# Two transformer layers in one program: new instruction lists for every engine, with tile 0 centred ahead of tile 1's statistics and zero products ahead of the wait for the identity

## Chip, cores and metric

The program runs on one Trainium2 chip, on its 8 cores at once; each core works on one sequence of the batch and none talks to another. The metric is the device time in microseconds of the slowest core. Cores 0 to 3 lie on one die, 4 to 7 on the other.

## What is computed

The input is x, 8 sequences of 256 tokens with 512 features. Four blocks follow one another, each on the normalised x and added to it:

```
x = x + attn_a(layernorm(x))     # causal over all 256 tokens
x = x + ffn(layernorm(x))        # base product + bias + low-rank experts
x = x + attn_b(layernorm(x))     # the same with weights of its own
x = x + ffn(layernorm(x))        # the same weights as before
```

Attention has 32 heads of 16 with 8 key-value heads, rotary positions, softmax, and an output product. The ffn block is x @ base_w.T + base_b, plus twice the sum over the 2 best of 8 experts (top 2 of the gate logits, weighed by their softmax) of a rank-16 product A, B.

## The kernel before

A core holds its 256 tokens as two tiles of 128. A "tile" s in the lists is one of four pairs of layer and half of the tokens: 0 and 1 are the two halves in the first layer (attention and ffn), 2 and 3 the same in the second. For each s the steps are: statistics, aggregate, centring (`a_stats`, `a_aggr`, `a_xn`, VectorE), reciprocal deviation (`a_rstd`, GpSimd), transposes by a product with the identity (`a_t`, TensorE), high part by a copy on ScalarE (`a_hi`) and low part as the difference on VectorE (`a_lo`). A product of tokens and weights is three products of high and low parts (`split_product`). Projections are `q` (4 chunks) and `kv` (2 halves); then rotary terms (`q_cs`, `k_cs`, `q_add`, `k_add`, VectorE), transposes (`q_ts`, `k_t`) and their copies (`qts`, `k_op`, ScalarE). `scores` are computed to find row maxima (`mx`, VectorE, 24 in all, two per scores group); the maxima enter the queries as a further column, which are transposed again (`q_tl`, `qtl`), and `logits` gives the shifted scores, transposed; `exp` (ScalarE), `causal` (GpSimd) and the value product `pv` follow, then `pv_copy`, `pv_t`, `heads`, `h_t`, `h_hi`, `h_lo`, the output product `o` and its addition `attn_x`. The ffn block has the same kind of front (`f_...`), `gate`, the chain from `gate_sum` to `gate_low` on VectorE, `base`, `low_t`, `low_copy`, `low_rank` and `ffn_x`.

Weights come as 21 blocks w0 to w20 (0 to 3 projections, 4 to 7 output, 8 gate, 9 to 12 base, 13 to 20 projections and output of the second layer), loaded by SyncE's queue one after another into eight landing places. Block k + 8 takes the place of block k, so its load waits for the low part of block k. ScalarE makes the high part (`w_hi`), VectorE the low part of w0 to w5, GpSimd of the others (`w_lo`).

The order of the work is written out by hand: each engine has one list of calls which it executes in that order, and each call first waits on semaphores for what it reads and for the bank of the accumulator that it overwrites. `ORDER` holds for each kind of step the order in which it occurs, from which the waited-for counts are taken (`nth`). The last number or numbers of a call are banks (0 to 7), what follows them is what must be done before the bank may be overwritten, and `fill` is a number of products of zeros that TensorE does before it waits for its operands. Such a zero product is two matmul instructions in the profile, as fp32 products of this kind are.

The lines that the change touches by itself, besides the lists:

```
def a_t(s, h, t, *free, fill=0):
    w.wait_ge(S["c_iden"], 16)
    ready(t, free, fill)
    w.wait_ge(S["a_xn"], nth("a_xn", s))
```

## Time and profile before

| | us |
|---|---|
| median of 3 runs | 148.39 |
| lowest, highest | 148.31, 149.55 |
| the profiled execution | 149.1 |
| its slowest core's span (core 3) | 147.6 |
| its fastest core's span (core 6) | 144.0 |
| TensorE busy on core 3 | 126.3 (86%) |
| VectorE, ScalarE, GpSimd busy | 87.0, 64.8, 54.5 |

The span is from a core's first to its last instruction in the profiled execution. All timelines of the rows are of core 3 where no other core is named. Matmul ends are modelled, so the busy time of TensorE overstates its work; the starts are what is read. The granted clock is a share of 2.4 GHz.

### The profile page before, as it was taken

How to read it: one execution, taken by the hardware profiler on the slowest of the kernel's cores; microseconds unless marked ns; L12 is line 12 of the kernel's file. 1: busy time of each engine (PE TensorE's matmuls, PEld its weight loads, DVE VectorE, ACT ScalarE, POOL GpSimd, SP SyncE). 2: the span in 40 equal slices, each digit the busy share in tenths (PEclk: the TensorE clock that was granted, in tenths of full speed). 3: DMA queues.
4: the chain of work that ended last, by engine and by line, in shares of the span. 5: the costliest groups of instructions: out<-in, count | busy, mean ns of one | idle time of the engine just before them, and what ended most of it. 6: DMA issues, size and time to landing. Idle time of an engine off the chain costs nothing.

```text
span 147.6 us, 2771 instructions; the slowest of 8 cores (144.0 to 147.6 us)
## 1 busy us (share of the span) xinstructions
PE 126.3 (86%) x888; PEld 82.5 (56%) x888; DVE 87.0 (59%) x182; ACT 64.8 (44%) x113; POOL 54.5 (37%) x60
## 2 busy tenths in 40 slices
...
PEclk9999998888559999999999999999999999999998
...
GB/s 102 221 296 261 100 243 302 293 152 0 0 144 2 0 0 7 0 0 0 0 4 2 0 0 0 4 0 2 0 4 0 0 0 4 0 2 0 61 11 71
DMA packets 4861, 8.44 MB, mean 57 GB/s; under 512 B 496, under 2 KB 1776, under 8 KB 4848
## 3 DMA queue, kind: packets, MB, share of 16 engines
...
## 4 chain that ended last, share of the span: by engine, by line
PE 60%; DVE 20%; issue 9%; ACT 6%; DMA 2%; DVEq 1%; SPq 0%; ACTq 0%
PE PP L280 49%; DVE QE L733 6%; PE PP L336 4%; PE PP L285 4%; ACT PT L569 3%; DMA iden<-in_iden 2%; DVE Rs L232 2%; DVE Rc L223 2%; PE PP L402 2%; DVE QE L721 2%; DVE TL L663 1%; ACT QTs L499 1%; DVE st L619 1%; DVE X L814 1%; ACT TH L499 1%
## 5 line engine op out<-in xcount | busy, mean ns | idle before, releaser
L733 DVE TENSOR_REDUCE QE<-PP 128x4 f32<-128x1024 f32 (+1 forms) x24 | 28.3, 1220 | 12.0 <-PE PP L280 11.8
L569 ACT ACTIVATE PT<-PP 128x1024 f32<-128x1024 f32 x24 | 23.5, 1023 | 11.7 <-PE PP L280 11.7
L876 POOL TENSOR_SCALAR_AFFINE_SELECT PT<-PT 128x1024 f32<-128x1024 f32 x16 | 17.4, 1102 | 25.2 <-ACT PT L569 25.2
L280 PE MATMUL PP<-idle 128*128 128x256 f32 x44 | 13.5, 456 | 7.7 <-DMA iden<-in_iden 4.8
L499 ACT ACTIVATE TH<-PP 128x256 fp32r<-128x256 f32 x24 | 8.5, 385 | 24.8 <-PE PP L285 24.7
L663 DVE TENSOR_TENSOR TL<-PP,TH 128x256 fp32r<-128x256 f32 x24 | 9.6, 420 | 14.2 <-ACT TH L499 14.2
L280 PE MATMUL PP<-KT,QTs 29*128 29x128 f32 (+1 forms) x256 | 15.1, 368 | 2.3 <-DVE QE L733 1.1
L280 PEld LDWEIGHTS PP<-idle 128*128 128x128 f32 x44 | 9.7, 232 | 10.3 <-issue 8.7
L280 PE MATMUL PP<-QTl,KT 17*128 17x512 f32 x96 | 14.7, 681 | 0.2 <-DVE TL L663 0.2
L280 PEld LDWEIGHTS PP<-KT,QTs 29*128 29x128 f32 x256 | 11.0, 203 | 6.8 <-issue 6.7
L280 PE MATMUL PP<-PT,V 128*32 128x512 f32 x96 | 13.7, 642 | 1.0 <-ACT PT L569 0.8
L336 PE MATMUL PP<-iden,QE 128*128 128x128 f32 x64 | 10.5, 300 | 2.7 <-DVE QE L721 1.6
L336 PEld LDWEIGHTS PP<-iden,QE 128*128 128x128 f32 x64 | 7.6, 150 | 8.7 <-issue 8.5
L209 POOL TENSOR_TENSOR WOl<-Land,WOh 128x512 fp32r<-128x512 f32 x6 | 9.4, 1582 | 7.7 <-ACT WOh L499 7.7
L863 POOL TENSOR_SCALAR ve<-mv 128x1 f32<-128x1 f32 x8 | 3.2, 401 | 24.0 <-DVE mv L636 24.0
L280 PE MATMUL PP<-WQh,TH 128*128 128x512 f32 (+1 forms) x32 | 11.8, 368 | 0.0
L280 PE MATMUL PP<-WQh,TL 128*128 128x512 f32 (+1 forms) x32 | 10.9, 340 | 0.0
L280 PE MATMUL PP<-WQl,TH 128*128 128x512 f32 (+1 forms) x32 | 10.9, 340 | 0.0
L619 DVE BATCH_NORM_STATS2 st<-X 128x6 f32<-128x512 f32 x8 | 5.5, 693 | 8.2 <-DMA X<-in_x 7.7
L883 POOL TENSOR_TENSOR X<-X,bias 128x512 f32<-128x512 f32 x4 | 5.1, 1274 | 12.9 <-DVE XN L647 12.9
L285 PEld LDWEIGHTS PP<-iden,XN 128*128 128x128 f32 x48 | 5.4, 141 | 7.5 <-issue 6.6
L285 PE MATMUL PP<-iden,XN 128*128 128x128 f32 x48 | 8.2, 280 | 1.6 <-DVE XN L647 1.4
...
## 6 DMA issues: line engine op xcount, KB each, us to landing
...
```

The costliest lines, as they stand in the source:

```text
L209: e.tensor_tensor(chunks[k][2], landing(k), chunks[k][1].bitcast(F32), ALU.subtract).then_inc(S[low_kind(k)], 1)
L280: return e.matmul(o, lhs, rhs, start=start, stop=stop, skip_group_check=True)
L285: ins = e.transpose(bank(t)[:, P * k:P * k + P], x, iden[:, :])
L336: ins = e.transpose(bank(t)[:, P * j:P * j + P], QE[:, s % 2, G, j, :, :].rearrange("p c d -> p (c d)"), iden[:, :])
L499: return e.activation(dst, src, ACT.Copy)
L569: e.activation(PT[:, r, :], two(t), ACT.Exp, scale=HD ** -0.5).then_inc(S["exp"], 1)
L619: e.bn_stats(st6[:, f, i, :], X[:, i, :]).then_inc(S[c + "_stats"], 1)
L663: e.tensor_tensor(TL[:, s % 2, rows, :].rearrange("p k t -> p (k t)"), bank(t)[:, 0:256], TH[:, s % 2, rows, :].rearrange("p k t -> p (k t ...
L733: e.tensor_reduce(dst, src, AX.X, ALU.max).then_inc(S["mx"], 1)
L863: e.tensor_scalar(ve[:, f, i:i + 1], mv[:, f, i, 1:2], EPS, None, ALU.add).then_inc(S[c + "_eps"], 1)
L876: e.affine_select(out=blk, in_=blk, compare_op=ALU.is_ge, fill=0.0, base=0, pattern=[[0, 8], [1, P]], channel_multiplier=-1).then_inc(S["c ...
L883: e.tensor_tensor(x, x, bias[:, :], ALU.add).then_inc(S["bias_x"], 1)
```

## The change

In `a_t` the wait for the identity now stands behind the zero products. On VectorE tile 0 is centred, its two low parts and the low part of w0 are done before tile 1's statistics. TensorE does five zero products in place of nine ahead of the first transpose, begins the first product after tile 0's transposes, and tile 1's transposes stand behind it. Beyond the head all lists are new: the order of tile 1's score groups, of weight copies on ScalarE and low parts on GpSimd, of tile 2's attention relative to tile 3's projections, of the last ffn blocks, and most banks. The number of steps of each kind is the same; the zero products are 17 in place of 22. The diff, cut to its core:

```diff
-    "a_t": "01 00 10 11 20 21 30 31",
+    "a_t": "01 00 10 11 21 20 30 31",
-    "scores": "000 010 111 110 100 101 200 210 300 311 301 310",
+    "scores": "000 010 111 101 110 100 200 210 311 300 301 310",
-    "w_hi": "00 01 02 03 04 05 06 08 09 07 11 10 12 13 14 15 16 19 18 20 17",
-    "w_lo_dve": "00 01 02 03 05 04",
-    "w_lo_pool": "06 08 07 09 10 13 12 14 15 11 16 19 17 20 18",
+    "w_hi": "00 01 02 03 04 05 06 07 08 09 10 11 12 13 15 14 16 19 17 18 20",
+    "w_lo_dve": "00 01 02 03 04 05",
+    "w_lo_pool": "06 08 07 11 10 13 14 15 12 16 09 19 20 17 18",
-            store(2, 0); store(2, 1); store(3, 0); store(3, 1)
+            store(2, 1); store(2, 0); store(3, 1); store(3, 0)
             def a_t(s, h, t, *free, fill=0):
+                ready(t, free, fill)
                 w.wait_ge(S["c_iden"], 16)
-                ready(t, free, fill)
                 w.wait_ge(S["a_xn"], nth("a_xn", s))
-            a_t(0, 1, 0, fill=9); a_t(0, 0, 1); a_t(1, 0, 2); a_t(1, 1, 3); q(0, 0, 3, ("a_lo", "11"), fill=3)
-            q(1, 0, 2); kv(0, 0, 1, fill=1); q(0, 1, 3); q(0, 2, 3); kv(0, 1, 1); q(0, 3, 3); q(1, 1, 2); kv(1, 0, 0)
-            q(1, 2, 2); kv(1, 1, 0); q(1, 3, 2); k_t(0, 3, ("q_cs", "0"))
-            q_ts(0, 0, 1, ("k_cs", "0"), ("v_copy", "0")); q_ts(0, 1, 4)
-            scores(0, 0, 0, 6, 0, ("k_cs", "1"), ("v_copy", "1"), ("qts", "00"))
...
-            logits(0, 1, 0, 4, 2, ("qtl", "01"), ("exp", "0001")); pv(0, 0, 0, 0, 0, 1, ("mx", "1100")); q_tl(1, 1, 1)
...
-            low_rank(0, 0, 1); o(1, 0, 0, ("h_lo", "11")); o(1, 1, 0); o(1, 2, 0); a_t(2, 0, 1, ("ffn_x", "01"))
-            o(1, 3, 0); a_t(2, 1, 4, ("h_lo", "10")); kv(2, 0, 5, ("low_copy", "0"), fill=4)
...
-            logits(2, 0, 0, 2, 6, ("qtl", "20"), ("mx", "2101")); q_tl(2, 1, 5, ("k_op", "3"))
-            q_ts(3, 1, 4, ("q_cs", "3"), fill=2); q_ts(3, 0, 6, ("exp", "2001")); logits(2, 1, 0, 0, 2, ("mx", "2100"))
-            scores(3, 0, 0, 4, 6, ("qts", "30"), ("qtl", "21")); pv(2, 0, 0, 2, 2, 3, ("exp", "2101"))
-            scores(3, 1, 1, 0, 6, ("exp", "2100"), ("mx", "3001")); pv_t(2, 0, 2, ("pv_copy", "20"))
...
-            o(3, 1, 3); h_t(3, 1, 2, ("heads", "31")); base(2, 1, 0); o(3, 2, 3); o(3, 3, 3)
-            low_t(2, 2, ("h_lo", "31")); base(2, 2, 0); base(2, 3, 0); f_t(3, 0, 1, ("gate_sum", "2"))
-            f_t(3, 1, 3, ("attn_x", "3")); low_rank(2, 1, 0); low_rank(2, 0, 0); gate(3, 0, 1, ("f_lo", "30"))
-            base(3, 0, 2, ("low_copy", "2")); gate(3, 1, 1); base(3, 1, 2); base(3, 2, 2); base(3, 3, 2)
-            low_t(3, 3, ("f_lo", "31")); low_rank(3, 0, 2); low_rank(3, 1, 2)
+            a_t(0, 1, 0, fill=5); a_t(0, 0, 1); q(0, 0, 1, ("a_lo", "00"), fill=2); a_t(1, 0, 0, fill=4); a_t(1, 1, 2)
+            q(0, 1, 1); kv(0, 0, 3); q(0, 2, 1); kv(1, 0, 0, ("a_lo", "10")); q(0, 3, 1); kv(0, 1, 3); q(1, 0, 4)
+            kv(1, 1, 0); q(1, 1, 4); q(1, 2, 4); q(1, 3, 4); k_t(0, 5); q_ts(0, 0, 0, ("k_cs", "1"), ("v_copy", "1"))
+            k_t(1, 1, ("q_cs", "0")); q_ts(0, 1, 3); scores(0, 0, 0, 6, 4, ("q_cs", "1"), ("k_op", "0"), fill=1)
+            scores(0, 1, 0, 0, 2, ("qts", "01"), ("k_op", "1"), ("a_lo", "11")); q_ts(1, 0, 4, ("mx", "0001"))
...
+            scores(1, 0, 1, 2, 4, ("exp", "0001"), ("mx", "1110"))
+            logits(0, 1, 0, 0, 6, ("qtl", "01"), ("exp", "0000")); pv(0, 0, 0, 2, 1, 0, ("mx", "1010"), fill=1)
...
+            low_t(0, 7); base(0, 3, 3); pv_t(1, 0, 6, ("pv_copy", "10")); low_rank(0, 1, 3); low_rank(0, 0, 3)
+            h_t(1, 0, 2, ("h_lo", "11")); o(1, 0, 2, ("h_lo", "10")); o(1, 1, 2); a_t(2, 1, 3, ("ffn_x", "00"))
+            a_t(2, 0, 6, ("heads", "10")); o(1, 2, 2); o(1, 3, 2); kv(2, 0, 3, ("a_lo", "21"))
+            q(2, 0, 6, ("a_lo", "20")); kv(2, 1, 3); q(2, 1, 6); f_t(1, 0, 2, ("attn_x", "1")); q(2, 2, 6)
...
+            scores(2, 0, 0, 4, 0, ("exp", "1000")); low_t(1, 3, ("qts", "20")); low_rank(1, 0, 2)
+            scores(2, 1, 0, 6, 4, ("k_op", "2"), ("qts", "21"), ("mx", "2000")); low_rank(1, 1, 2)
+            q_tl(2, 0, 3, ("low_copy", "1")); logits(2, 0, 0, 0, 4, ("mx", "2101")); q_tl(2, 1, 3, ("qtl", "20"))
+            logits(2, 1, 0, 6, 0, ("mx", "2100"), ("exp", "2000"), fill=3); a_t(3, 0, 3, ("qtl", "21"))
+            a_t(3, 1, 2, ("ffn_x", "11")); pv(2, 0, 0, 4, 0, 1, ("exp", "2001")); kv(3, 0, 3, ("a_lo", "30"))
+            q(3, 0, 2, ("a_lo", "31")); kv(3, 1, 3); q(3, 1, 2); pv_t(2, 0, 6, ("exp", "2100")); q(3, 2, 2)
+            pv(2, 1, 0, 3, 3, 2, ("k_cs", "3"), ("v_copy", "3")); q(3, 3, 2); k_t(3, 6, ("heads", "20")); h_t(2, 0, 7)
+            pv_t(2, 1, 3, ("pv_copy", "21")); q_ts(3, 1, 2, ("q_cs", "3"), fill=1); q_ts(3, 0, 6, ("k_op", "3"))
+            h_t(2, 1, 3, ("heads", "21")); scores(3, 1, 1, 0, 4); scores(3, 0, 0, 2, 6, ("qts", "30"), ("h_lo", "21"))
+            scores(3, 0, 1, 0, 4, ("mx", "3111")); o(2, 0, 2, ("mx", "3000")); o(2, 1, 2)
...
+            h_t(3, 0, 4, ("exp", "3101")); pv(3, 1, 0, 2, 0, 1); base(2, 1, 1); pv_t(3, 1, 2, ("pv_copy", "31"))
+            o(3, 0, 4, ("h_lo", "30")); h_t(3, 1, 2, ("heads", "31")); o(3, 1, 4); base(2, 2, 1); o(3, 2, 4)
+            o(3, 3, 4); gate(2, 1, 0); base(2, 3, 1); f_t(3, 0, 4, ("attn_x", "3")); f_t(3, 1, 5)
+            gate(3, 0, 4, ("f_lo", "30")); base(3, 0, 0, ("gate_sum", "2")); gate(3, 1, 4); base(3, 1, 0)
+            low_t(2, 5, ("f_lo", "31")); base(3, 2, 0); low_rank(2, 1, 1); base(3, 3, 0); low_rank(2, 0, 1)
+            low_t(3, 5, ("low_copy", "2")); low_rank(3, 0, 0); low_rank(3, 1, 0)
-            tab(); a_hi(0, 1, 0); a_hi(0, 0, 1); a_hi(1, 0, 2); a_hi(1, 1, 3); w_hi(0); w_hi(1); w_hi(2); w_hi(3)
-            w_hi(4); w_hi(5); w_hi(6); v_copy(0, 1); w_hi(8); w_hi(9); w_hi(7); v_copy(1, 0); k_op(0, 3); qts(0, 0, 1)
-            qts(0, 1, 4); w_hi(11); w_hi(10); w_hi(12); w_hi(13); w_hi(14); qts(1, 0, 0); qts(1, 1, 1); k_op(1, 6)
...
+            tab(); a_hi(0, 1, 0); a_hi(0, 0, 1); w_hi(0); w_hi(1); w_hi(2); a_hi(1, 0, 0); a_hi(1, 1, 2); w_hi(3)
+            w_hi(4); w_hi(5); w_hi(6); w_hi(7); w_hi(8); v_copy(0, 3); w_hi(9); v_copy(1, 0); w_hi(10); w_hi(11)
+            w_hi(12); k_op(0, 5); w_hi(13); k_op(1, 1); qts(0, 0, 0); qts(0, 1, 3); w_hi(15); w_hi(14); w_hi(16)
+            qts(1, 0, 4); qts(1, 1, 5); qtl(0, 0, 6); exp(0, 0, 0, 1, 2, 0); qtl(0, 1, 0); exp(0, 0, 0, 0, 6, 1)
...
+            qts(2, 0, 3); gate_exp(1); qts(2, 1, 7); low_copy(1, 3); qtl(2, 0, 3); exp(2, 0, 0, 0, 0, 0, ("pv", "100"))
+            exp(2, 0, 0, 1, 4, 1); qtl(2, 1, 3); a_hi(3, 0, 3); a_hi(3, 1, 2); exp(2, 1, 0, 1, 0, 2); pv_copy(2, 0, 4)
...
-            a_stats(0); a_aggr(0); a_stats(1); a_xn(0); a_aggr(1); a_xn(1); a_lo(0, 1, 0); a_lo(0, 0, 1); a_lo(1, 0, 2)
-            a_lo(1, 1, 3); w_lo(0); ext_set(); w_lo(1); w_lo(2); w_lo(3); w_lo(5); w_lo(4); k_cs(0, 1); q_cs(0, 3)
-            k_add(0); q_add(0); k_cs(1, 0); q_cs(1, 2); k_add(1); q_add(1); mx(0, 0, 0, 1, 0); mx(0, 0, 0, 0, 6)
...
+            a_stats(0); a_aggr(0); a_xn(0); a_lo(0, 1, 0); a_lo(0, 0, 1); w_lo(0); a_stats(1); a_aggr(1); ext_set()
+            a_xn(1); w_lo(1); w_lo(2); a_lo(1, 0, 0); w_lo(3); w_lo(4); w_lo(5); a_lo(1, 1, 2); q_cs(0, 1); k_cs(0, 3)
+            k_cs(1, 0); k_add(0); q_add(0); k_add(1); q_cs(1, 4); q_add(1); mx(0, 0, 0, 1, 4); mx(0, 0, 0, 0, 6)
+            mx(0, 1, 0, 0, 0); mx(0, 1, 0, 1, 2); mx(1, 1, 1, 1, 0); mx(1, 1, 1, 0, 4); mx(1, 0, 1, 0, 2)
...
+            gate_mix(0); gate_w0(0); heads(1, 1, 2); gate_low(0); h_lo(1, 1, 2); heads(1, 0, 6); ffn_x(0, 1, 3)
+            ffn_x(0, 0, 3); h_lo(1, 0, 2); a_stats(2); a_aggr(2); a_xn(2); a_lo(2, 1, 3); a_lo(2, 0, 6); attn_x(1, 2)
...
+            f_lo(3, 1, 5); gate_mid(2); gate_mix(2); gate_w0(2); gate_low(2); gate_sum(3, 4); top2(3); gate_gap(3)
+            top2_at(3); masks(3); gate_mid(3); gate_mix(3); gate_w0(3); gate_low(3); ffn_x(2, 1, 1); ffn_x(2, 0, 1)
+            ffn_x(3, 1, 0); ffn_x(3, 0, 0)
-            idle_zero(); ones(); a_rstd(0); a_rstd(1); w_lo(6); w_lo(8); w_lo(7); w_lo(9); w_lo(10); w_lo(13); w_lo(12)
-            w_lo(14); w_lo(15); causal(0, 0, 0, 0); causal(0, 0, 1, 1); w_lo(11); causal(0, 1, 0, 2)
...
+            idle_zero(); ones(); a_rstd(0); a_rstd(1); w_lo(6); w_lo(8); w_lo(7); w_lo(11); w_lo(10); w_lo(13)
+            w_lo(14); w_lo(15); w_lo(12); w_lo(16); causal(0, 0, 1, 0); causal(0, 0, 0, 1); causal(0, 1, 1, 2)
+            causal(0, 1, 0, 3); slot_zero(2); w_lo(9); causal(1, 1, 1, 2); slot_zero(3); causal(1, 1, 0, 3); f_rstd(0)
...
```

## Rows read from the trace of the kernel before

**Rows 1.** The page: span of the slowest core, and granted clock in 40 slices.
```profile
span 147.6 us, 2771 instructions; the slowest of 8 cores (144.0 to 147.6 us)
...
PEclk9999998888559999999999999999999999999998
```

**Rows 2.** Cores: span and mean granted clock of core 7.
```profile
core 7: 144.2 us, clock 0.986
```

**Rows 3.** Timeline of core 3, the head: start, duration (us), engine, line, operation.
```profile
1.06 0.31 POOL L847 MEMSET idle<- 128x256 f32 x1 [0.38 <-POOLq L895]
...
4.48 0.70 DVE L619 BATCH_NORM_STATS2 st<-X 128x6 f32<-128x512 f32 x1 [4.48 <-DMA X<-in_x]
...
4.81 6.64 PE L280 MATMUL PP<-idle 128*128 128x256 f32 x18 [4.81 <-DMA iden<-in_iden]
...
8.65 0.69 DVE L619 BATCH_NORM_STATS2 st<-X 128x6 f32<-128x512 f32 x1 [3.19 <-DMA X<-in_x]
9.26 0.47 DVE L647 TENSOR_SCALAR XN<-X,mv 128x512 f32<-128x512 f32 x1
...
12.84 3.06 ACT L499 ACTIVATE WQh<-Land 128x768 fp32r<-128x768 f32 x4
...
15.00 0.58 PE L280 MATMUL PP<-WQh,TH 128*128 128x512 f32 x1
```

**Rows 4.** Timeline of core 3, from the key addition to the first maxima.
```profile
22.70 1.18 DVE L702 TENSOR_TENSOR KE<-Rc,Rs 128x128 f32<-128x128 f32 x1
...
26.53 1.12 ACT L499 ACTIVATE QTs<-PP 128x512 f32<-128x512 f32 x2 [1.00 <-PE PP L336]
...
27.38 2.44 PE L280 MATMUL PP<-KT,QTs 29*128 29x128 f32 x64 [0.42 <-ACT QTs L499]
...
27.58 0.27 DVE L702 TENSOR_TENSOR KE<-Rc,Rs 128x128 f32<-128x128 f32 x1
...
28.95 4.62 DVE L733 TENSOR_REDUCE QE<-PP 128x8 f32<-128x1024 f32 x4 [0.49 <-PE PP L280]
```

**Rows 5.** Busy time from 38 to 43 us, core 3, then core 7; clock stands third from the end.
```profile
38.00:43.00 5.00, 4.85 (x29) 1.61 (x22) 2.36 (x2) 2.21 (x4) 3.28 (x3) 0.50 0.19 69
...
38.00:43.00 5.00, 4.38 (x44) 1.90 (x40) 2.75 (x4) 2.92 (x4) 4.90 (x6) 1.00 0.37 103
```

**Rows 6.** Timelines of VectorE, core 3, then core 7: attention added to tile 0.
```profile
55.14 0.69 DVE L751 TENSOR_TENSOR X<-PP,X 128x512 f32<-128x512 f32 x1 [2.16 <-PE PP L280]
...
51.62 0.69 DVE L751 TENSOR_TENSOR X<-PP,X 128x512 f32<-128x512 f32 x1 [2.15 <-PE PP L280]
```

**Rows 7.** Timeline of SyncE on core 3: the load of w8, and those of w13 to w16.
```profile
14.85 0.38 SPq L253 DMA_DIRECT2D Land<-in_wg  x1
...
19.96 4.65 SPq L253 DMA_DIRECT2D Land<-in_wqb  x4
```

**Rows 8.** Issue to landing: w0 (issued 1.97); then w12 (19.6) and w13 (19.96).
```profile
DMA to landing us min/median/max: 4.5/4.5/4.5
...
DMA to landing us min/median/max: 5.5/6.1/6.8
```

**Rows 9.** Timeline of core 3: tile 1's first output product, zero products ahead of layer 2.
```profile
69.77 0.47 PE L280 MATMUL PP<-WOh,TH 128*128 128x512 f32 x1 [0.23 <-DVE TL L663]
...
73.50 1.89 PE L280 MATMUL PP<-idle 128*128 128x256 f32 x8
```

**Rows 10.** Timeline of core 3: two exponentials of tile 2, first scores of tile 3.
```profile
98.48 1.94 ACT L569 ACTIVATE PT<-PP 128x1024 f32<-128x1024 f32 x2 [1.42 <-PE PP L280]
...
102.21 1.15 PE L280 MATMUL PP<-KT,QTs 29*128 29x256 f32 x16
```

**Rows 11.** The page's groups of instructions: the value products.
```profile
L280 PE MATMUL PP<-PT,V 128*32 128x512 f32 x96 | 13.7, 642 | 1.0 <-ACT PT L569 0.8
```

**Rows 12.** Timeline of core 3, the last gate chain: its sum, its low-rank transpose.
```profile
139.93 0.44 DVE L757 TENSOR_REDUCE glo<-PP 128x136 f32<-128x272 f32 x1 [0.93 <-PE PP L280]
...
142.43 0.30 PE L430 MATMUL PP<-iden,glo 128*128 128x128 f32 x1 [0.59 <-DVE glo L803]
```

More of the change, by code:

```diff
@@ L455, in _ @@
-            pv(1, 1, 1, 1, 0, 1, ("attn_x", "0")); f_t(0, 0, 0, ("h_lo", "01")); f_t(0, 1, 2, ("qtl", "10"))
-            pv(1, 1, 0, 1, 2, 3); logits(1, 0, 0, 6, 4, ("exp", "1011")); gate(0, 0, 0, ("f_lo", "00"))
-            base(0, 0, 1, ("pv_copy", "11")); gate(0, 1, 0); pv(1, 0, 1, 4, 4, 5, ("exp", "1001")); base(0, 1, 1)
-            pv(1, 0, 0, 4, 3, 2); pv_t(1, 1, 0, ("gate_sum", "0")); base(0, 2, 1); pv_t(1, 0, 4, ("pv_copy", "10"))
-            low_t(0, 5); h_t(1, 1, 0, ("heads", "11")); base(0, 3, 1); h_t(1, 0, 4, ("heads", "10")); low_rank(0, 1, 1)
@@ L481, in _ @@
-            logits(3, 1, 0, 4, 6, ("exp", "3110"), ("f_lo", "21")); pv_t(3, 0, 0, ("pv_copy", "30"))
-            pv(3, 1, 1, 2, 0, 1, ("exp", "3111")); h_t(3, 0, 3); base(2, 0, 0, ("heads", "30")); pv(3, 1, 0, 2, 3, 2)
-            o(3, 0, 3, ("h_lo", "30")); gate(2, 0, 1, ("f_lo", "20")); pv_t(3, 1, 2, ("pv_copy", "31")); gate(2, 1, 1)
-            o(3, 1, 3); h_t(3, 1, 2, ("heads", "31")); base(2, 1, 0); o(3, 2, 3); o(3, 3, 3)
-            low_t(2, 2, ("h_lo", "31")); base(2, 2, 0); base(2, 3, 0); f_t(3, 0, 1, ("gate_sum", "2"))
@@ new lines, in _ @@
+            o(0, 0, 2, ("h_lo", "00")); o(0, 1, 2); q_tl(1, 0, 0, ("exp", "1111")); o(0, 2, 2)
+            logits(1, 1, 0, 4, 6, ("mx", "1001"), ("exp", "1110")); o(0, 3, 2); pv(1, 1, 1, 3, 3, 2, ("h_lo", "01"))
+            logits(1, 0, 1, 0, 6, ("qtl", "10"), ("exp", "1101")); pv(1, 1, 0, 3, 1, 0); f_t(0, 0, 2, ("attn_x", "0"))
+            f_t(0, 1, 4, ("exp", "1100")); logits(1, 0, 0, 0, 6, ("exp", "1011")); gate(0, 0, 2, ("f_lo", "00"))
+            base(0, 0, 3, ("pv_copy", "11")); gate(0, 1, 2); base(0, 1, 3); pv(1, 0, 1, 6, 2, 3, ("exp", "1001"))
@@ new lines, in _ @@
+            f_t(1, 1, 7, ("low_copy", "0")); q(2, 3, 6); base(1, 0, 2, ("f_lo", "10")); gate(1, 0, 7, ("f_lo", "11"))
+            base(1, 1, 2); gate(1, 1, 7); base(1, 2, 2); k_t(2, 6, ("q_cs", "2"))
+            q_ts(2, 0, 3, ("k_cs", "2"), ("v_copy", "2")); base(1, 3, 2); q_ts(2, 1, 7, ("gate_sum", "1"))
+            scores(2, 0, 0, 4, 0, ("exp", "1000")); low_t(1, 3, ("qts", "20")); low_rank(1, 0, 2)
+            scores(2, 1, 0, 6, 4, ("k_op", "2"), ("qts", "21"), ("mx", "2000")); low_rank(1, 1, 2)
```

105 lines of the change are left out of this document (41 added, 64 removed), and 30 rows, old and new, of the table ORDER.

## Prediction

> **What bounds the kernel now.** I read the page first: a span of 147.6 us on the slowest core, TensorE busy nearly everywhere, and a clock row with a dip to 5 tenths in two slices [rows 1]. Next to it stands core 7 of the same execution, 144.2 us [rows 2]. The profiled execution as a whole took 149.1 us, so 1.5 us lie outside the slowest core's span; the median of three runs is 148.39, 0.7 below it. I work on the profiled execution and take 0.7 off at the end.
>
> Then the timeline by stage. In the **head** the first real product of TensorE runs at 15.00 [rows 3]. What it waits for is a chain: VectorE takes tile 0's statistics at 4.48, then stands in order behind tile 1's statistics, which start at 8.65 when that tile has landed; only then is tile 0 centred (9.26). TensorE meanwhile does nine zero products from 4.81, when the identity has landed, to 11.45, past the point at which the centred tile is there. ScalarE reaches the first weight copy at 12.84, VectorE its low part a little later. From 15.00 the twelve product groups of tiles 0 and 1 run without a hole until 24.2, so the head is a latency chain and then a TensorE-bound stretch. The **first scores** come at 27.38, right after the query copy at 26.53, and the row maxima follow from 28.95 [rows 4]. **After that** TensorE is the bound with VectorE's maxima woven in: its holes are short. So the change is judged by two things: how early the head ends, and how many holes the new order leaves later, since the products themselves are the same ones.
>
> One more thing is on the path. On core 3 the granted clock is 0.50 from 38 to 43 while core 7 has 1.00 over the same time [rows 5]. The sum tile 0 + attention is added at 55.14 on core 3 and at 51.62 on core 7, 3.5 us apart, and their spans differ by 3.4 [rows 1, 2, 6]. Part of it (0.9 us, before the maxima start) comes from the 0.81 level and later landings; about 2.5 from the half clock. The time of the kernel is that of its slowest core, so these 2.5 us are in it.
>
> **The head, part by part.** (a) Tile 0 is centred straight after its own aggregate: 4.48 + 0.70 statistics + 0.3 aggregate, so it starts at 5.6 and is ready at 6.05 (0.47, [rows 3]) instead of 9.73. (b) Five zero products stand ahead of the identity's wait, so they start when the zeros are written, about 1.4; nine took 6.64 us, 0.74 each, so five end by 5.1, or 5.7 at the slower pace of the first ones. Either end is before 6.05: they cost nothing, being covered by tile 0's statistics. (c) Two transposes of tile 0, the copies and low parts: in before these took 11.45 to about 13.1, so I place tile 0's last low part at 8.3 and ScalarE's first weight copy at 7.8, 5.0 us earlier than 12.84. The first weight block lands at 6.5 (issued at 1.97, 4.5 to landing, [rows 8]). Its copy 0.86, its low part 0.96: the first product runs at 9.8 instead of 15.00. That is 5.2 us, but little of it survives, as the next steps wait. (d) Tile 1's statistics now stand behind the first low part on VectorE (9.75), its centring behind the constants (1.3 us): 12.5. Its transposes follow; four zero products cover that. (e) The third and fourth weight blocks land at about 11.5 and 13.8; with VectorE's low parts in line (five more at 0.96 and 0.7) the last product of tile 0 runs at 16.4 to 17.1, and all of tiles 0 and 1 end near 21.5 instead of 24.2: 2.7 us.
>
> **The moved DMAs.** The blocks w0 to w20 share eight landing places, so the load of w8 waits for the low part of w0. It was issued at 14.85 and would now be issued at 9.75; w13, issued at 19.96, would be at about 17.3 [rows 7]. Yet the engines are full until about 14.5 in any case, and stay full now: at the 280 to 300 KB per us of the first 14 us, w8 to w12 with bias and low-rank weights (1.8 MB) are in at about 21.9, w13 at 23.3 (before: 19.6 + 5.5 = 25.1 and 19.96 + 6.8 = 26.8, [rows 8]). The new ScalarE list puts the copies of w10, w11, w12 ahead of tile 0's key copies, and of w13 ahead of tile 1's; the query copies wait behind all of these. That is a wait that wasn't there. It gives: key copies at 22.6, the copy of w13 at 23.45, tile 1's keys 24.35, first query copy 24.9 (before 26.53), scores 25.7 (27.38), maxima 27.2 (28.95). The head's gain on the path is thus **1.7 us**, not 5.2. If TensorE alone bound it, it would be 2.7; if w13 came no earlier than before, the query copy would come at about 28.1 and the gain of 1.7 turn into 1.5 lost.
>
> Of the kernel's own rows: VectorE's key addition took 1.18 us beside a GpSimd subtraction at 22.70 and 0.27 without one at 27.58 [rows 4]. The new GpSimd list has subtractions at 22.0 to 26.5, where tile 1's two additions stand; 2.0 us more still let VectorE be ready for the maxima at 27. The Trainium skill (SBUF — State Buffer, "SBUF: two separate sides") says that a VectorE operation with two inputs in SBUF and a GpSimd operation exclude each other for the whole instruction. By that rule tile 0's query addition, which I have at 21.4 to 22.1, would lose another 0.6 if it slipped behind the subtraction at 22.0; the trace agrees with the rule at 22.70.
>
> **Attention of tiles 0 and 1.** The maxima are 1.16 us each (4.62 for four, [rows 4]) and their order changes, not their number. I followed the waits of the new list one by one: the exponentials, the value products and the output products come out at the same distance behind the first maxima, and the 1.7 us stay. One new wait: the first output product of tile 1 now waits for the low part of its second half (the bank is shared with it), which on VectorE stands behind two residual updates of tile 0. In before it waited 0.2 [rows 9]; now about 1.2. **+0.9**.
>
> **The start of the second layer.** Before, the four zero products at 73.50 took 1.89 us ahead of the first key-value product [rows 9]. Now the last two output products stand behind the transposes and cover this: **-1.5**.
>
> **Tile 2 before tile 3.** Before, tile 3's transposes and projections are woven into tile 2's scores. Now tile 2's scores, maxima and logits run first with little between. Between its two logits ScalarE must do two exponentials (1.94 for two, [rows 10]) and a query copy (0.6); TensorE has 0.6 of its own there and three zero products: 2.2 us of hole, where before tile 3's work stood. Two holes of 0.7 come ahead of it, waits for maxima. Tile 2's two value products (before, both stand behind tile 3's first scores; 13.7 us for 12 such groups, 1.14 each, [rows 11]), transposes and head transposes are now ahead of tile 3's scores: 2 x 1.14 + 4 x 0.4, 3.9 us moved forward. So tile 3's first scores come later relative to the rest (102.21 before, [rows 10]), but then its eight maxima run back to back, 9.8 us instead of 11.8, and less is left behind them. Walking it to the end of tile 3's output products I get a net **+1.8** for this stage, the least sure term: 0 to +3.5.
>
> **The tail.** Before, the last gate chain starts at 139.93 and its low-rank transpose runs at 142.43, with TensorE idle ahead of it [rows 12]. Now tile 2's two low-rank products (0.5 each) and a base product come between the last gate product and that transpose: 3.4 us of work in a 2.5 us chain, half of it already overlapping: **+0.5**. Stores are the same four, in another order, and wait for the same last update: 0.
>
> The other zero products (2 and 4 in the head, then 1, 1, 3, 1) lie in holes that my walk finds; if a hole were absent, its 0.5 us each would be on the path.
>
> **Sum.** -1.7 + 0.9 - 1.5 + 1.8 + 0.5 = 0.0 on a core at equal clock. One correction on core 3: the stall between its fourth and fifth maximum (about 1.0 us, ScalarE late with tile 1's keys) goes, since these are copied earlier: -0.4 net of what is late next. So 149.1 - 0.4 = 148.7, and on the scale of the median 148.0.
>
> **The rivals.** (A) The sum, with some core of eight again at half clock for some us: 147.0 to 149.3. Chance 0.39.
> (B) **No core falls to half clock**, or only where TensorE has holes anyway. For: only some cores fell before, and the new list has a zero product ahead of the first value products, just where it fell. Against: the stretch of thin work ahead (scores and logits) is as long as before. 2.5 off: 145.5. Chance 0.22.
> (C) **The later order costs nothing**: the +1.8 is 0 and the DMAs are earlier by one us more: 145.2 to 146.2. Chance 0.12.
> (D) **ScalarE's queue behind the weights** (slower): the price is the landing of w13. It decides when w13 lands after about 25.2; at its old 26.8 the scores come 3.2 us later than in my sum: 151.2. For: eight cores load at once, and the extra traffic is earlier for all. Against: the engines stood nearly still for 2 us before, which the new order fills. Chance 0.13.
> (E) **A second fall of the clock** in the thin stretch from 21.5 to 25.7, of which TensorE works 2.3 us: +2.3, the price of core 3, 150.3. Before, TensorE stood as idle at 24 to 25.7 and no core fell there. Chance 0.14. The Trainium skill (TensorE: Matmul & The Clock Gate, "What's actually happening") says that the clock is halved after idleness and given back by activity. The trace shows both in the 0.50 and 1.00 of rows 5; by this rule the new hole speaks for E and the early zero products against it in the head.
>
> **How the numbers follow.** Forecast 148.0, A's. A measurement of this kernel can tell about 1% from no change. Faster by over 1% (under 146.9): B and C, 0.34; within: A, 0.39; slower (over 149.9): D and E, 0.27. The range 145.3 to 150.4 leaves out the far half of D, and bits of B and E, some 0.2. A's own range is 147.0 to 149.3.
>
> **What would show it.** In the profile after: zero products from about 1.4, tile 0's centring near 5.6, the first product near 9.8; products of tiles 0 and 1 ending near 21.5; scores at 25.7 with the query copy waiting behind weight copies; a hole of some 2 us between tile 2's two logits; maxima of tile 3 back to back; one or more cores with a stretch at 0.50. I am wrong if the head's 2.7 us arrive whole at the first maxima, if the hole in tile 2 is absent, or if the clock row shows no 5.

## Result and the profile after

The changed kernel takes **155.47 us** (median of 4 runs, 154.41 to 156.00) where the kernel before takes 148.38 (4 runs, 148.31 to 149.55): ratio 1.046, 95% interval 1.033 to 1.059. It is slower by 7.1 us, beyond the range of the prediction (145.3 to 150.4). Runs that a slower state of one die had disturbed are left out of the ratios, here and below, but not out of the medians (where too few others were left, only medians are given); the profiled execution after, 155.75, counts among them by a hair (dies at 152.7 and 151.1), but lies within the others' 154.41 to 156.00.

The page and three lines of the core list of the changed kernel answer [rows 1, 2]: the span, the clock in 40 slices, and two of the better cores beside the slowest.

```profile
span 154.2 us, 2753 instructions; the slowest of 8 cores (149.0 to 154.2 us)
...
PEclk9977999598589999999999999999959999999598
```
```profile
core 1: 149.2 us, clock 0.987
core 2: 154.2 us, clock 0.930
...
core 5: 149.0 us, clock 0.974
```

Two things stand there at once. The clock row has five dips where [rows 1] had one. Below, a "fall" is such a stretch at 0.50 of the full 2.4 GHz, and "full clock" is 1.00. And core 1, whose mean clock is that of core 7 before [rows 2], still needs 149.2 us against 144.2, of which a fall in its tail explains only 0.9. So there are two costs, not one.

**The head**, answering [rows 3] (timeline of core 2: VectorE, TensorE):

```profile
4.29 0.69 DVE L616 BATCH_NORM_STATS2 st<-X 128x6 f32<-128x512 f32 x1 [4.29 <-DMA X<-in_x]
...
5.38 0.49 DVE L644 TENSOR_SCALAR XN<-X,mv 128x512 f32<-128x512 f32 x1
...
9.91 0.69 DVE L616 BATCH_NORM_STATS2 st<-X 128x6 f32<-128x512 f32 x1
```
```profile
1.52 4.61 PE L280 MATMUL PP<-idle 128*128 128x256 f32 x10 [1.52 <-POOL idle L844]
8.06 1.10 PE L280 MATMUL PP<-idle 128*128 128x256 f32 x4 [1.26 <-DVE TL L660]
10.14 0.77 PE L280 MATMUL PP<-WQh,TH 128*128 128x512 f32 x1 [0.99 <-DVE WQl L209]
```

Tile 0 is centred at 5.38 instead of 9.26, the first product runs at 10.14 instead of 15.00. The path to the first maxima (ScalarE, then TensorE and VectorE; answers [rows 4]):

```profile
22.46 0.63 ACT L496 ACTIVATE WBh<-Land 128x512 fp32r<-128x512 f32 x1 [1.68 <-DMA Land<-in_wb]
23.31 1.28 ACT L496 ACTIVATE WBh<-Land 128x512 fp32r<-128x512 f32 x2 [0.22 <-DMA Land<-in_wb]
24.50 0.46 ACT L546 ACTIVATE KT<-PP,con 128x256 f32<-128x256 f32 x1
...
26.12 1.09 ACT L496 ACTIVATE QTs<-PP 128x512 f32<-128x512 f32 x2
```
```profile
26.87 3.65 PE L280 MATMUL PP<-KT,QTs 29*128 29x128 f32 x64 [0.82 <-ACT QTs L496]
```
```profile
29.15 1.23 DVE L730 TENSOR_REDUCE QE<-PP 128x8 f32<-128x1024 f32 x1 [3.25 <-PE PP L280]
```

ScalarE stands before the landings of the base blocks and then copies them, with tile 0's keys behind; VectorE waits 3.25 us for scores that take 3.65 instead of the 2.44 of [rows 4], as they run largely at half clock.

**The clock by stretch** (core 2; after the length: busy time of TensorE, its weight loads, VectorE, ScalarE and GpSimd, then the clock, DMA share and GB/s; answers [rows 5]):

```profile
26.00:33.00 7.00, 5.55 (x81) 5.00 (x84) 3.85 (x4) 5.14 (x9) 6.63 (x5) 0.76 0.18 67
36.00:43.00 7.00, 6.50 (x36) 2.36 (x34) 2.84 (x3) 3.65 (x5) 3.87 (x4) 0.58 0.01 2
104.00:108.00 4.00, 2.66 (x18) 1.79 (x16) 3.08 (x7) 1.29 (x4) 0.00 (x0) 1.00 0.00 0
108.00:116.00 8.00, 6.18 (x54) 4.48 (x54) 6.98 (x7) 0.83 (x2) 0.00 (x0) 0.79 0.01 2
...
142.00:148.00 6.00, 5.46 (x21) 4.54 (x22) 3.52 (x19) 0.89 (x4) 0.79 (x1) 0.72 0.00 0
```

Near 27 to 33 us six cores fall to 0.50, at 108 to 115 again six, in the tail seven; besides, three fall at 8 to 14, two at 37 to 44 and one at 91 to 95. In before three cores fell once ahead of the last update, at 36 to 44. Ahead of the last fall TensorE of core 2 waited twice, for tile 3's centring and its low part:

```profile
140.91 0.63 PE L285 MATMUL PP<-iden,XN 128*128 128x128 f32 x4 [1.42 <-DVE XN L644]
142.54 0.36 PE L280 MATMUL PP<-WG,TH 128*128 128x272 f32 x1 [0.99 <-DVE TL L660]
```

Core 4 had the same two waits, 1.42 and 0.99, and kept 1.00 behind them, up to 148 us (its segment III, below, is 12.08): a hole goes ahead of a fall, but does not always bring one.

**Four marks on VectorE** take the rest apart: the first maximum, attention added to tile 1 (start of layer 2), attention added to tile 3, the last update (its end). First core 2 of the changed kernel (its first maximum, 29.15, stands above), then its core 1, then cores 7 and 3 of the kernel before (core 3's first maximum, 28.95, is in [rows 4]).

```profile
74.44 0.69 DVE L748 TENSOR_TENSOR X<-PP,X 128x512 f32<-128x512 f32 x1 [0.27 <-PE PP L280]
...
138.40 0.69 DVE L748 TENSOR_TENSOR X<-PP,X 128x512 f32<-128x512 f32 x1 [1.88 <-PE PP L280]
...
151.14 0.88 DVE L811 SCALAR_TENSOR_TENSOR X<-PP,rs,X 128x256 f32<-128x256 f32 x2 [0.96 <-PE PP L280]
```
```profile
27.73 2.36 DVE L730 TENSOR_REDUCE QE<-PP 128x8 f32<-128x1024 f32 x2 [2.77 <-PE PP L280]
...
70.45 0.69 DVE L748 TENSOR_TENSOR X<-PP,X 128x512 f32<-128x512 f32 x1 [0.26 <-PE PP L280]
...
133.55 0.69 DVE L748 TENSOR_TENSOR X<-PP,X 128x512 f32<-128x512 f32 x1 [1.89 <-PE PP L280]
...
146.16 0.88 DVE L811 SCALAR_TENSOR_TENSOR X<-PP,rs,X 128x256 f32<-128x256 f32 x2 [0.96 <-PE PP L280]
```
```profile
28.05 2.36 DVE L733 TENSOR_REDUCE QE<-PP 128x8 f32<-128x1024 f32 x2 [0.44 <-PE PP L280]
...
70.02 0.69 DVE L751 TENSOR_TENSOR X<-PP,X 128x512 f32<-128x512 f32 x1 [1.36 <-PE PP L280]
...
130.15 0.69 DVE L751 TENSOR_TENSOR X<-PP,X 128x512 f32<-128x512 f32 x1 [0.40 <-PE PP L280]
...
140.98 0.88 DVE L814 SCALAR_TENSOR_TENSOR X<-PP,rs,X 128x256 f32<-128x256 f32 x2 [2.23 <-PE PP L280]
```
```profile
73.55 0.69 DVE L751 TENSOR_TENSOR X<-PP,X 128x512 f32<-128x512 f32 x1 [1.35 <-PE PP L280]
...
133.68 0.69 DVE L751 TENSOR_TENSOR X<-PP,X 128x512 f32<-128x512 f32 x1 [0.42 <-PE PP L280]
...
144.51 0.88 DVE L814 SCALAR_TENSOR_TENSOR X<-PP,rs,X 128x256 f32<-128x256 f32 x2 [2.23 <-PE PP L280]
```

Taken on all eight cores, each of the three segments between the marks has one value to within some 0.1 us where the clock holds at 1.00, and jumps to other values where it falls. That makes them a fine gauge. In us:

| segment | before, core 7 | before, core 3 | after, full clock | after, core 2 |
|---|---|---|---|---|
| first maximum (where) | median 28.64 | 28.95 | median 27.55 (run e1_zeros_all) | 29.15 |
| I: to tile 1's attention | 41.97 | 44.60 | 42.72 | 45.29 |
| II: to tile 3's attention | 60.13 | 60.13 | 63.10 | 63.96 |
| III: to the last update | 11.71 | 11.71 | 12.06 (run e1_zeros_all) | 13.62 |

Core 2 ends 6.6 us after core 3 before. The first maximum is the coarse one. Before's 28.64 is the median of eight cores that all stood at 0.81, a level between the two, from 23 us (no other profile here has it there), and with the changed head cores at full clock have it at 26.4 to 27.9 (e1_zeros_all, e5_new_first_old_second and e12_zeros_late below). So the -1.1 and the 1.3 of the next lines may each be some 0.7 off or more, in opposite senses; their sum is not touched.

The segments at full clock give the order's part: -1.1 (head) + 0.75 + 2.97 + 0.35 = **+3.0**. The remainders give the clock's part: 1.3 ahead of the first maximum, nothing in I (both cores fell there), 0.9 in II, 1.6 in III = **+3.7**.

### The profile page after: what moved, and what is told of

Read it like the earlier page. It is cut to its first block, busy times and chain, and to the rows that moved or that the text cites. A ratio compares the mean times of both kernels' runs of the same rounds, so it can differ in the third digit from the quotient of the medians.

```text
span 154.2 us, 2753 instructions; the slowest of 8 cores (149.0 to 154.2 us)
## 1 busy us (share of the span) xinstructions
PE 130.2 (84%) x878; PEld 83.9 (54%) x878; DVE 87.5 (57%) x182; ACT 65.1 (42%) x113; POOL 54.0 (35%) x60
## 3 DMA queue, kind: packets, MB, share of 16 engines
q1 hardware_dynamic: 4848, 8.28, 19.6%
## 4 chain that ended last, share of the span: by engine, by line
PE 56%; DVE 16%; ACT 8%; DMA 8%; issue 8%; DVEq 1%; SPq 1%; ACTq 0%
PE PP L280 50%; DVE QE L730 7%; DMA Land<-in_wb 4%; DMA Land<-in_wqa 4%; ACT PT L566 3%; PE PP L285 3%; PE PP L336 2%; DVE QE L718 2%; ACT TH L496 1%; DVE WQl L209 1%; PE PP L402 1%; ACT WQh L496 1%; DVE TL L660 1%; DVE Rs L232 1%; DVE XN L741 1%
## 5 line engine op out<-in xcount | busy, mean ns | idle before, releaser
L280 PE MATMUL PP<-KT,QTs 29*128 29x128 f32 (+1 forms) x256 | 16.8, 405 | 3.9 <-DVE QE L730 2.7
L280 PEld LDWEIGHTS PP<-KT,QTs 29*128 29x128 f32 x256 | 12.6, 233 | 9.0 <-issue 8.9
L280 PE MATMUL PP<-idle 128*128 128x256 f32 x34 | 12.5, 514 | 5.6 <-POOL idle L844 1.5
L860 POOL TENSOR_SCALAR ve<-mv 128x1 f32<-128x1 f32 x8 | 3.7, 459 | 33.2 <-DVE mv L633 33.2
L280 PEld LDWEIGHTS PP<-idle 128*128 128x128 f32 x34 | 8.3, 259 | 9.4 <-issue 7.9
L336 PE MATMUL PP<-iden,QE 128*128 128x128 f32 x64 | 9.6, 278 | 2.0 <-DVE QE L718 1.4
L209 POOL TENSOR_TENSOR WOl<-Land,WOh 128x512 fp32r<-128x512 f32 x6 | 8.1, 1364 | 7.6 <-ACT WOh L496 7.6
L336 PEld LDWEIGHTS PP<-iden,QE 128*128 128x128 f32 x64 | 7.0, 141 | 6.5 <-issue 6.1
L496 ACT ACTIVATE QTl<-PP 128x512 f32<-128x512 f32 x8 | 4.8, 599 | 13.6 <-PE PP L336 13.5
L496 ACT ACTIVATE NE<-PP 128x512 f32<-128x512 f32 x8 | 4.8, 605 | 11.1 <-PE PP L280 11.1
```

What stands on the lines that cost most here:

```text
L209: e.tensor_tensor(chunks[k][2], landing(k), chunks[k][1].bitcast(F32), ALU.subtract).then_inc(S[low_kind(k)], 1)
L280: return e.matmul(o, lhs, rhs, start=start, stop=stop, skip_group_check=True)
L336: ins = e.transpose(bank(t)[:, P * j:P * j + P], QE[:, s % 2, G, j, :, :].rearrange("p c d -> p (c d)"), iden[:, :])
L496: return e.activation(dst, src, ACT.Copy)
L860: e.tensor_scalar(ve[:, f, i:i + 1], mv[:, f, i, 1:2], EPS, None, ALU.add).then_inc(S[c + "_eps"], 1)
```

## Experiments

Each short diff shows the core of the edit. A helper `zeros(t, n)` issues n zero products in a free bank t. The zero products are miscounted in several expectations: e1_zeros_all adds 19 (5 of them at 21 to 30 us), e2_zeros_at_21 adds 5 and e7_zeros_and_copies_first 17. The kernel before has 22.

### Does the clock cost it: zero products in the holes

```
-a_t(0, 0, 1); q(0, 0, 1, ("a_lo", "00"), fill=2)
+a_t(0, 0, 1); zeros(2, 2); q(0, 0, 1, ("a_lo", "00"), fill=4)
...
-scores(3, 0, 1, 0, 4, ("mx", "3111"))
+zeros(0, 2, ("mx", "3110")); scores(3, 0, 1, 0, 4, ("mx", "3111"))
...
-base(2, 3, 1); f_t(3, 0, 4, ("attn_x", "3")); f_t(3, 1, 5)
+base(2, 3, 1); zeros(3, 3); f_t(3, 0, 4, ("attn_x", "3")); f_t(3, 1, 5); zeros(3, 2)
```

> The changed kernel with 18 more zero products of TensorE (there were 17), each 128x256 in a bank that is free at that point and placed where TensorE stands waiting: 4 in the head (7 to 10 us), 4 at 21 to 30 us, 5 around tile 3's maxima (101 to 111 us), 5 in the tail (134 to 137 us). The output stays the reference's. Theory 1 (the granted clock falls behind TensorE's own holes, and that costs some 5 of the 7 us on the slowest cores): the stretches at 0.50 get fewer or vanish, every core's span goes to what cores 1 and 5 showed or below, 148 to 149 us, and the time to 149.5 to 151.5. Theory 2 (the new order costs it, the clock is a companion): zero products add work to TensorE, the time stays at 155 to 157 us. If the clock holds and the time is still over 153, the clock isn't the cause.

Measured: 152.76 us (before 149.14), ratio 1.024 (1.014 to 1.033). The core list:

```profile
core 0: 147.8 us, clock 1.000
core 1: 151.0 us, clock 0.977
core 2: 146.7 us, clock 0.993
core 3: 147.5 us, clock 0.995
core 4: 147.4 us, clock 0.997
```

More work on TensorE, and six of eight cores end at 146.7 to 147.8; five of them ended 3.9 to 7.5 us later without it. The time came out 1.3 above what I expected, since two cores still fell, one at 90 to 97 (segment II 66.2), one at 34 to 41. Segment III is 12.06 on every core. The clock is a cause; it is not the whole: core 0, at 1.000, is 3.6 us behind core 7 before.

> The changed kernel with only those 4 more zero products that lie between the last product of tiles 0 and 1 and the first maxima (21 to 30 us). Output as the reference's. Theory 1: the stretch at 0.50 near 27 to 33 us vanishes on the six cores that had it, the later ones at 108 to 115 and in the tail stay; each such core gains 1 to 2 us and the time is 152.5 to 154.5. Theory 2: 155 to 156, whatever the clock row shows.

Measured: 154.26, ratio 1.037 (1.028 to 1.046). The first maxima come at 27.5 in the median (28.9 without); segments II (63.9) and III (13.5) stay, as expected.

> The changed kernel with 10 of the 18 more zero products: those around tile 3's maxima (101 to 111 us) and in the tail (134 to 137 us), none before. Output as the reference's. Theory of the clock: the segment from tile 3's attention to the last update goes from 13.62 to 12.06 on all cores, that from tile 1's attention to tile 3's from 63.96 to 63.1 on those that fell at 108 to 115; those that fall at 27 to 43 still do. Time 153 to 154.5. Rival: 155 to 156.

Measured: 153.25 (before 149.37). Segment III is 12.07 on every core; II is 63.09 on six, 64.7 on two that fell at 89 to 94, behind the hole between tile 2's two logits, a place that I had not listed. Both halves of the remedy work where they stand and nowhere else.

The counter-test, the kernel before with every `fill` left out (e3_before_no_zeros, meant as the same, gave no time):

> The kernel before with all of its zero products left out and nothing else changed. Output as the reference's. In the traces so far three segments of a core's time have one value each at full clock, whatever the core: first maximum to tile 1's attention 41.97 in this order, from there to tile 3's 60.13, from there to the last update 11.7. If the clock falls behind holes, leaving the fillers out adds a fall in the head or in tile 1's logits on most cores (a segment of 43.6 to 44.7 instead of 41.97) and near 80 to 90 us: time 150 to 154. Rival (fillers only take TensorE's time): 147.5 to 149, segments at their old values or 0.3 below.

Measured: 148.94 (before 149.37), so the rival has the time, and the falls that I expected in segment I did not come: one core fell there (44.2), where before's profile has three. But further on the trace has both effects at once. Busy times from 96 to 104 us of core 0, then core 3:

```profile
96.00:104.00 8.00, 7.07 (x40) 3.31 (x40) 2.26 (x3) 4.77 (x7) 4.46 (x4) 0.59 0.00 1
...
96.00:104.00 8.00, 6.47 (x68) 3.48 (x68) 4.02 (x4) 5.37 (x8) 4.45 (x4) 1.00 0.00 1
```

Three cores fall there, as none did in before's profile: segment II is 61.6 on them. On the five others it is 59.2, shorter than 60.13: the eight zero products of the second layer cost 0.9 us on every core, and save 2.4 on those that would fall, 1.5 net.

### Where does the order cost it: parts of the two kernels joined

> The kernel before with the change's head alone: tile 0 is centred ahead of tile 1's statistics, five zero products ahead of the wait for the identity, and the order of the transposes, copies and products of tiles 0 and 1 up to the key transposes as in the changed kernel (before's banks); everything from the key transposes on as before. Output as the reference's. Theory 1 and theory 2 both say that the head's gain of 1.7 us at the first scores is kept if the clock stays: 146 to 147.5. Theory 1 adds that the stretch at 0.50 near 27 to 33 us comes with the head (products end earlier, the query copies don't): then 148.5 to 150.5.

```
-a_stats(0); a_aggr(0); a_stats(1); a_xn(0); a_aggr(1); a_xn(1); a_lo(0, 1, 0); a_lo(0, 0, 1); ...
+a_stats(0); a_aggr(0); a_xn(0); a_lo(0, 1, 0); a_lo(0, 0, 1); w_lo(0); a_stats(1); ...
```

Measured: 147.23 (before 149.14). First maxima at 27.06 in the median and 25.55 to 26.14 on two cores that kept full clock; four cores fell near 24 to 28 and two near 8 to 12. Segments II and III are those of before to 0.05. The head pays, and brings falls of its own. The falls came, but not the 148.5 to 150.5 that I had tied to them: only one of them lies in segment I (44.2, core 2), and the others show at the first maxima alone, by some 1 us.

> The kernel before with the early head and 7 more zero products: 4 in the head between the transposes and the first product, 3 at 21 to 25 us ahead of the query transposes and of tile 0's first scores. Output as the reference's. Theory of the clock: with the head alone five cores fell to 0.50 near 8 or 24 us; here they no longer do, the spread of spans (140.9 to 146.5 over its three undisturbed executions) narrows to 141 to 144, falls near 36 to 42 stay on some, and the time is 145 to 146.8 (147.2 with the head alone). Rival (zero products only add work): 147 to 148.

Measured: **146.06** (before 149.70), ratio 0.981 (0.971 to 0.992). First maxima 25.98 in the median, no fall before 32 us; one core still fell at 34 to 41 and set the time.

> The kernel of the run head_and_zeros (before with the early head and 7 more zero products) with 3 more, in tile 1's score and logit stretch at 32 to 37 us, where each fast core of that run was at full clock but one fell (first maximum to tile 1's attention 44.2 instead of 42.0, the slowest core by 1.8). Output as the reference's. Theory of the clock: no core falls, all spans 141 to 143.5, time 144.3 to 145.5 (146.06 before). Rival: 0.2 to 0.6 us each of work on the path, segment at 42.5 to 43.5, time 146 to 147.

```
-scores(1, 1, 0, 0, 6, ("exp", "0000"), ("mx", "1110")); logits(0, 1, 0, 4, 2, ...
+zeros(0, 1, ("exp", "0000")); scores(1, 1, 0, 0, 6, ("mx", "1110")); zeros(2, 1, ...); logits(0, 1, 0, 4, 2, ...
```

Measured: **145.42** beside 149.37 of the kernel before. In the profile no core falls in any segment; spans 142.4 to 143.4. Segment I is 42.82 on seven cores instead of 42.01: the three zero products cost 0.8 on every core and take 2.2 from the one that would fall. It is not always so: in one of the four executions (147.49) a core still ended at 145.9. The median is 0.6 below e8_head_and_zeros, and three of the four times (144.91 to 145.43) lie below every time measured for the kernel before (146.49 at the least), so this kernel beats both.

> The changed kernel up to the output products of tile 1, and from tile 2's transposes on the order of the kernel before (with the banks fitted at the seam). Output as the reference's. Read against core 7 of before (first maximum 28.05, tile 3's attention added at 130.15) and core 1 of the changed kernel (27.73 and 133.55). The theory now: two separate costs. The order costs some 6 us against an early head followed by the old order at full clock: 1.9 between the last products and the first maxima (ScalarE's key and query copies behind weight copies), 0.6 in layer 1 and the start of layer 2, 2.6 from tile 2 before tile 3, 0.7 behind it; the falling clock costs up to 6 more on the slowest cores. By it, this kernel has first maxima at 27.4 to 27.8 on a core at full clock, tile 3's attention at 130.0 to 130.7, spans of 143.5 to 147.5 with the half clock at 27 to 33 on most cores but none at 108 to 115, and a time of 148 to 150.5. The rival (the clock alone: order neutral) gives the same place for tile 3's attention as the changed kernel, 133 to 133.5, once its cores are at full clock.

Measured: 148.82 (before 149.70), ratio 0.997 (0.991 to 1.004): no loss left. Segment I is 42.5 in the median, II 60.13 and III 11.70 on every core, the last two as before; no fall between 44 us and the last update.

> The kernel before with the early head (as in the run before_new_head) up to tile 1's second output product, and from tile 2's transposes on the lists of the changed kernel. Output as the reference's. By the theory of two costs: first maxima at 25.5 to 26.2, tile 1's attention added at 67.5 to 68.5 as with the head alone, tile 3's at 130.7 to 131.3 (128.3 with the head alone), and the half clock at 108 to 115 and in the tail comes back on most cores, so spans of 145 to 150 and a time of 149.5 to 152. The rival (clock alone, order neutral): tile 3's attention at 128 to 129 on a core with full clock.

Measured: 153.13 (before 149.70). On core 5 segment I is 42.97, II 63.09, III 13.62, and seven cores fall between 84 and 116. I expected tile 3's attention 1.2 to 1.8 us earlier than it came (132.47): tile 1's attention is already late (69.38), as the seam, where tile 2's transposes stand ahead of tile 1's last two output products, costs 0.95 there. The whole loss of II and III comes with the second layer's lists.

The seam and the start of the second layer alone, on top of the fastest kernel (`e10_head_more_zeros`; in the second pair of lines only the first arguments of the calls are shown):

```
-o(1, 2, 0); a_t(2, 0, 1, ...); o(1, 3, 0); a_t(2, 1, 4, ...); kv(2, 0, 5, ..., fill=4)
+a_t(2, 1, 1, ...); a_t(2, 0, 4, ...); o(1, 2, 0); o(1, 3, 0); kv(2, 0, 5, ...)
...
-q(2, 0); f_t(1, 1); f_t(1, 0); q(2, 1); kv(2, 1); gate(1, 0); gate(1, 1); base(1, 0); q(2, 2) ...
+q(2, 0); kv(2, 1); q(2, 1); f_t(1, 0); q(2, 2); f_t(1, 1); q(2, 3); base(1, 0); gate(1, 0) ...
```

> The kernel of the run head_more_zeros (old order with the early head, no core at half clock) with only the start of the second layer in the changed order: tile 2's transposes ahead of tile 1's last two output products, no zero products ahead of tile 2's key-value product, tile 2's products before tile 1's feed-forward ones, its keys and queries before tile 1's gate. From tile 3's transposes on the old order: tile 3 is woven into tile 2's attention. Output as the reference's. The whole changed second layer costs 3.0 us against the old one from tile 1's attention to tile 3's (63.09 against 60.13). If my two terms for it were right in kind (start of the layer -1.5, tile 2 before tile 3 plus), the segment is 58.2 to 59.2 here, all the loss lies in tile 2 before tile 3, and the time is 143.9 to 144.9. Rival: the start gains nothing, as tile 2's early keys only wait; then 59.9 to 60.5 and 145.2 to 145.8. Second rival: the start itself is the loss (tile 1's gate late, its updates at 87 instead of 82 us, so tile 3's statistics late): 61.5 to 63, 147 to 148.5.

Measured: 149.21, ratio 0.999 (0.994 to 1.004), so 3.8 us above the kernel it starts from. Segment I 43.73 (from 42.82) on every core; II 61.44 on three cores, 62.95 on the five that fall at 84 to 92. Timelines of core 5 (TensorE, then VectorE), and then VectorE of core 2 of `e10_head_more_zeros`:

```profile
67.71 0.63 PE L286 MATMUL PP<-iden,XN 128*128 128x128 f32 x4 [0.97 <-DVE XN L650]
...
79.13 0.63 PE L337 MATMUL PP<-iden,QE 128*128 128x128 f32 x4 [1.22 <-DVE QE L724]
...
86.55 0.63 PE L286 MATMUL PP<-iden,XN 128*128 128x128 f32 x4 [1.94 <-DVE XN L650]
```
```profile
78.80 0.43 DVE L760 TENSOR_REDUCE glo<-PP 128x136 f32<-128x272 f32 x1
...
84.83 0.69 DVE L622 BATCH_NORM_STATS2 st<-X 128x6 f32<-128x512 f32 x1
88.48 2.36 DVE L736 TENSOR_REDUCE QE<-PP 128x8 f32<-128x1024 f32 x2
```
```profile
75.11 0.43 DVE L760 TENSOR_REDUCE glo<-PP 128x136 f32<-128x272 f32 x1
...
81.53 0.69 DVE L622 BATCH_NORM_STATS2 st<-X 128x6 f32<-128x512 f32 x1
85.92 2.36 DVE L736 TENSOR_REDUCE QE<-PP 128x8 f32<-128x1024 f32 x2
```

The second rival holds: at full clock at its lower end, with the falls above its time. The transposes ahead of the output products wait 0.97 for tile 2's centring. Tile 2's keys are early, but counted from each core's first maximum (26.11 and 25.46) tile 1's gate sum is 3.0 us later, and with it the statistics of tile 3 (2.7) and tile 2's own maxima (1.9). The start costs 0.9 (segment I) + 1.3 (segment II) = 2.2 us at full clock, and 1.5 more through the clock on five of eight cores.

### Two repairs that did not repair

> The changed kernel with the 18 more zero products less two at tile 0's first scores, and ScalarE's two key copies and tile 0's two query copies moved ahead of the weight copies w10 to w13. Output as the reference's. If ScalarE's queue behind the weight landings is what holds the first maxima (27.4 to 27.7 now, 25.5 to 26.1 with the head alone), they come at 25.6 to 26.3 and a core at full clock ends at 145.8 to 146.3 instead of 147.5; time 150.5 to 151.7 against 152.8 with the zero products alone. The rival (VectorE's order or the early products, not ScalarE's queue, hold them): first maxima stay at 27 or later and the span at 147.5.

Measured: 152.13 (before 149.70), ratio 1.024 (1.010 to 1.038); span 147.4 on a core at 1.000. The first maxima come at 25.4 in the median (27.55), so ScalarE's queue behind the base and projection blocks is what held them. But segment I grows from 42.72 to 44.78, and what was gained in front is lost behind: the same weight copies now stand ahead of tile 1's query copies. Forecast half right, in the half that does not count.

> The changed kernel with the 18 more zero products, and in its second layer tile 1's last updates, tile 3's statistics and centring moved on VectorE from behind tile 2's four maxima to between the second and the third; tile 3's transposes and first two query products moved on TensorE ahead of tile 2's second logits (in place of three zero products). Output as the reference's. At full clock the segment from tile 1's attention to tile 3's is 63.09 in the changed order and 60.13 in the old one. If what costs these 3.0 us is that tile 3 starts late (its statistics at 88.2 against 83.3, its first maximum at 105.1 against 100.0), the segment falls to 60.5 to 61.8 and the time to 150.3 to 151.8 (152.76 with the zero products alone). Rival (tile 3's maxima standing back to back, or tile 2's products ahead of them, cost it): 62.5 to 63.5, time 152.3 to 153.

Measured: 157.00 (before 149.37), some 4 above e1_zeros_all. Core 0, which kept full clock, has 64.9 in segment II instead of 63.09, and the others fall at 88 to 100 (66.5 to 70.4), where three zero products had been taken out. Against core 0 of e1_zeros_all, whose first maximum is 0.1 earlier, tile 3's statistics did start 2.6 earlier (85.9 for 88.5), and yet its keys were added 2.0 later (100.0 for 98.0): what I pushed in delayed tile 2's maxima and logits, and tile 3's products stand behind those. That one step is late is no proof that moving it alone helps. How the 1.65 us that are left of segment II after `e13_new_start_only` (63.09 - 61.44) divide inside "tile 2 before tile 3" stays open; no run measures that part by itself.

## Why the prediction was wrong

- **The head** went as predicted up to the products: centring 5.38 (forecast 5.6), first product 10.14 (9.8). The first maxima were forecast at 27.2; cores at full clock have them at 26.4 to 27.9, but the six that fell at 27 to 33 at 27.9 to 29.6, so on most cores the gain of 1.7 is gone. The wait I named, ScalarE's queue behind the weight landings, is the right one (e7_zeros_and_copies_first moves it). With before's order of the copies the maxima come at 25.98 (e8_head_and_zeros), 2.7 us ahead of before: the figure that I had for a head that TensorE alone bounds. On core 2 the key and query copies came 1.9 and 1.2 later than I had them.
- **The wait of the first output product of tile 1** (+0.9): its idle time is 1.16 (forecast 1.2); segment I is longer by 0.75. But the joined kernels give that segment +0.5 for the new first layer and +0.95 for the seam, and in the change itself together 0.75, so these overlap.
- **The step that failed is the start of layer 2, -1.5.** I credited four zero products that vanish as time won. TensorE did reach tile 2's key-value product earlier, but what the next stage waited for was tile 1's gate, whose residual update feeds tile 3, and that was moved back (e13_new_start_only). Measured by itself: +2.2. The sign was wrong. 0.9 of the 2.2 is the seam, which overlaps with the item above: in the change the two terms together, forecast at -0.6, are 0.75 + 1.31 = +2.1.
- **Tile 2 before tile 3** (+1.8): 1.65 is left of segment II for it. The hole between the two logits is there: on core 1 a wait of 0.70 and 1.53 us of zero products, the 2.2 that I had; and tile 3's eight maxima do run back to back, 9.5 us (forecast 9.8).
- **The tail** (+0.5): 0.35 at full clock, but 1.9 as it ran.
- **The clock** is the second failure, and as large: it was put at nothing beyond before's single fall (A), or at one more (E, 0.14, +2.3), and cost the slowest core 3.7. All eight cores fell at least once, the slowest five times, up to seven cores at one place. E had the first place, though not on cores 1 and 5, and its price there is nearer 1.4 (median of the first maxima without and with zero products, 28.9 and 27.5, e2_zeros_at_21). Against E I held that no core fell there before; none went to 0.50, but all eight stood at 0.81 from 23 us. Nor was all of the 2.5 that I gave to core 3's fall the half clock's: cores 1 and 2, which had the 0.81 as long and did not fall, already need 0.5 to 0.6 more than core 7 in segment I. The hole between tile 2's logits I had listed, and core 3 did fall behind it (91 to 95); that it could bring a fall I did not ask, and the holes between tile 3's maxima and in the tail (1.42 and 0.99) I did not have at all. The Trainium skill (TensorE: Matmul & The Clock Gate, "What's actually happening") says that the throttled state is the default and activity releases it; with e1_zeros_all and e12_zeros_late this case agrees: five zero products in the tail give up to 1.56 us back on the cores that fell there, seven of eight without them and none with them.
- None of the rivals' numbers came true. D is not what happened: on core 2 the copy of w13 began at 25.12 without a wait, inside its limit of 25.2; ScalarE waited for w10 and w11 (1.68 and 0.22). B and C had it faster. And of the three signs by which I would be wrong none appeared: the head's 2.7 did not arrive whole, the hole in tile 2 is there, the clock row shows its 5. None of them looks at the start of the second layer, or at how many places bring a fall.

What made it an error of 7 us is that the two add up: each hole that the new order opens costs its own length, and then can cost half of TensorE's speed for the next few us.
